# A vision tower in one launch: order of the rotary tiles, ScalarE copies for GpSimd, scan products read from PSUM, and the place of the V products

## The edit

In the rotary stage the tiles come in the order K0, Q0, Q1, K1, K2, Q2, Q3, K3 on three pairs of banks. K0 is made ahead of the query code. ACT copies the query code out of PSUM, one bank at a time, where DVE copied both. For three of the eight tiles ACT copies the tile to SBUF and POOL multiplies the copy by the cosine, in place. The content tiles have banks of their own, the last of them behind the last rotary tile. The weights wkar are loaded first, with a semaphore that is shared with an earlier use. The last scores of the first group stand ahead of the second and third V products.

In the scan stage the list of states whose lower product DVE makes goes from 3, 7, 11, 14, 15 to 4, 9, 13, 15. For those states (but 15) the upper half is scanned first, the lower scan writes over its own input row in PSUM, and DVE's product reads it there, one scan later; PE broadcasts the row after next only behind that product. Both scans of state 15 write to PSUM.

```diff
-        BY_POOL = (0, 1, 2, 4, 5, 6, 8, 9, 10, 12, 13)
+        BY_POOL = tuple(n for n in range(NS) if n not in (4, 9, 13, 15))
+        IB = [PS[:, 2 * q:2 + 2 * q, :].rearrange("p b n -> p (b n)")[:, 0:NT] for q in range(2)]
+        HALF_OF = [(0, 1) if n in BY_POOL or n == NS - 1 else (1, 0) for n in range(NS)]
...
-        ROPE_TILE, CONTENT_TILE = (0, 1, 4, 5, 6, 7, 10, 11), (2, 8)
+        Q, K = 0, 1
+        ROPE_OF = ((K, 0), (Q, 0), (Q, 1), (K, 1), (K, 2), (Q, 2), (Q, 3), (K, 3))
+        ROPE_BANK, CONTENT_BANK = (2, 6, 4, 2, 6, 4, 6, 4), (0, 2, 0, 2)
...
             for k in range(7):
+                if k in COS_BY_POOL:
+                    i = COS_BY_POOL.index(k)
+                    pool.wait_ge(rrms_qc_ready, 1 + 2 + i + 1)
+                    x = rt[:, k % 4, 0, :].rearrange("p (b t) -> p b t", t=T)
+                    nc.gpsimd.tensor_tensor(x, x, rope_table(k, 0).broadcast_to([P, 16, T]), ALU.mult).then_inc(cos_made, 1)
+                    pool.wait_ge(cos_made, WKAR_IN + i + 1)
                 pool.wait_ge(rope_turned, 2 * k + 2)
...
+            for n in range(2):
+                act.wait_ge(kvq_mm, NTILE + 1 + n)
+                nc.scalar.copy(qc[:, half(n)], PS[:, 4 + n, 0:HALF]).then_inc(rrms_qc_ready, 1)
...
+            def keep_rope(k):
+                act.wait_ge(rope_turned, 2 * k + 1)
+                nc.scalar.copy(rt[:, k % 4, 0, :].rearrange("p (b n) -> p b n", b=2),
+                               PS[:, ROPE_BANK[k]:ROPE_BANK[k] + 2, 0:HALF]).then_inc(rrms_qc_ready, 1)
+
+            keep_rope(1)
+            keep_rope(3)
             for p in range(2):
                 for side in range(2):
-                    tile = CONTENT_TILE[p] + side
-                    act.wait_ge(rope_mm, tile + 1)
-                    src = PS[:, 2 * (tile % 4):2 * (tile % 4) + 2, 0:HALF]
+                    tile = 2 * p + side
+                    if tile == 1:
+                        keep_rope(5)
+                    act.wait_ge(content_mm, EMBEDDED + tile + 1)
+                    src = PS[:, CONTENT_BANK[tile]:CONTENT_BANK[tile] + 2, 0:HALF]
...
-            dve.wait_ge(kvq_mm, NTILE + 1)
-            nc.vector.tensor_copy(qc.rearrange("p (b n) -> p b n", b=2), PS[:, 2:4, 0:HALF]).then_inc(rrms_qc_ready, 1)
...
                 rope_product(k, 1).then_inc(rope_turned, 1)
-                rope_product(k, 0).then_inc(rope_read, 1)
+                if k not in COS_BY_POOL:
+                    rope_product(k, 0).then_inc(rope_read, 1)
...
+            def own_product(n, scans):
+                rows_landed(dve, n)
+                dve.wait_ge(scanned, scans)
+                dve.wait_ge(hc_used, n - 2)
+                nc.vector.tensor_tensor(hc[:, n % 3, :], IB[n % 2 if n < NS - 1 else 0], cb[:, n % CROWS, :],
+                                        ALU.mult).then_inc(hc_ready, 1)
+
             for n in range(1, NS):
                 dve.wait_ge(ib_mm, n + 2)
-                for c in range(2):
-                    k = 2 * n + c
+                for at, c in enumerate(HALF_OF[n]):
+                    k = 2 * n + at
                     dve.wait_ge(barA_ready, k + 1)
-                    if n >= STATES and c:
-                        dve.wait_ge(hcp_ready, n - STATES + 1)
-                    elif n >= STATES:
-                        low_product(dve, n - STATES)
-                    nc.vector.tensor_tensor_scan(hs[:, n % STATES, c, :], barA[:, k % BA, :], IB[n % 2], 0.0, ALU.mult, ALU.add).then_inc(scanned, 1)
-                    if n not in BY_POOL and c == (n < NS - 1):
-                        rows_landed(dve, n)
-                        dve.wait_ge(scanned, 2 * n + 1)
-                        if n >= 3:
-                            dve.wait_ge(hc_used, n - 2)
-                        nc.vector.tensor_tensor(hc[:, n % 3, :], hs[:, n % STATES, 0, :], cb[:, n % CROWS, :],
-                                                ALU.mult).then_inc(hc_ready, 1)
+                    if n == NS - 1:
+                        to = IB[c]
+                        dve.wait_ge(scanned, k)
+                    elif n in BY_POOL or c:
+                        to = hs[:, n % STATES, c, :]
+                        if n >= STATES and c:
+                            dve.wait_ge(hcp_ready, n - STATES + 1)
+                        elif n >= STATES:
+                            low_product(dve, n - STATES)
+                    else:
+                        to = IB[n % 2]
+                    nc.vector.tensor_tensor_scan(to, barA[:, k % BA, :], IB[n % 2], 0.0, ALU.mult, ALU.add).then_inc(scanned, 1)
+                    if at == 0 and n - 1 > 0 and n - 1 not in BY_POOL:
+                        own_product(n - 1, 2 * n)
+                    if at == 0 and n == NS - 1:
+                        own_product(n, 2 * n + 1)
...
+            pe.wait_ge(wkar_in, WKAR_IN)
+            rope_tile(0)
+            for n in range(2):
+                for c in range(2):
+                    last = mm(PS[:, 4 + n, 0:HALF], wq[:, c, :], xT[:, c, half(n)], start=c == 0, stop=c == 1)
+                last.then_inc(kvq_mm, 1)
...
+            rope_tile(1)
+            rope_tile(2)
+            tile_read(0)
+            rope_tile(3)
+            pe.wait_ge(kvrow_kvn_ready, NTILE + 1)
+            content_tile(0)
+            tile_read(1)
+            rope_tile(4)
+            tile_read(2)
+            rope_tile(5)
+            tile_read(3)
+            pe.wait_ge(dve_zeroed, 3)
+            content_tile(1)
+            pe.wait_ge(kvrow_kvn_ready, CONTENT_READ + 1)
+            content_tile(2)
+            tile_read(4)
+            rope_tile(6)
+            tile_read(5)
+            rope_tile(7)
+            pe.wait_ge(kvrow_kvn_ready, CONTENT_READ + 2)
+            content_tile(3)
...
-            pe.wait_ge(rope_read, 7)
-            make_v(0)
             pe.wait_ge(rope_done, 6)
             scores_of(0, 2)
-            make_v(1)
-            pe.wait_ge(rope_read, 8)
-            make_v(2)
+            tile_read(6)
+            make_v(0)
             pe.wait_ge(rope_done, 7)
             pe.wait_ge(rope_turned, 17)
             scores_of(0, 3).then_inc(s_mm, 1)
+            make_v(1)
+            tile_read(7)
+            make_v(2)
...
                 pe.wait_ge(scanned, 2 * n - 2)
-                broadcast(2 * (n % 2), inp3, n, ib_mm)
+                if n - 2 not in BY_POOL:
+                    low_product(pe, n - 2)
+                broadcast(inp3, n)
```

More of the change, by code:

```diff
@@ L311, in vit_tower @@
         rope_turned = sem("rope_turned")
+        wkar_in, content_mm = pos_in, embed_mm
+        WKAR_IN, EMBEDDED = 4 * 16, NTILE
+        cos_made = wkar_in
+        COS_BY_POOL = (1, 3, 5)
         v_mm, v_ready, pool_zeroed = sem("v_mm"), sem("v_ready"), sem("pool_zeroed")
@@ L445, in _ @@
             sp.wait_ge(embed_mm, NTILE)
-            for dst, name in ((wqa, "wqa"), (wqb, "wqb"), (w0flat[:, 2304:2304 + 2 * T + 2], "ropeq"), (wkar, "wkar")):
+            sp.dma_start(wkar, A["wkar"]).then_inc(wkar_in, 16)
+            for dst, name in ((wqa, "wqa"), (w0flat[:, 2304:2304 + 2 * T + 2], "ropeq"), (wqb, "wqb")):
                 sp.dma_start(dst, A[name]).then_inc(attn2_in, 16)
@@ L460, in _ @@
             sp.dma_start(w0dn[:, SHARED], A["w0dn"][0]).then_inc(dn_in[SHARED], 16)
-            sp.wait_ge(rope_mm, 12)
+            sp.wait_ge(rope_mm, 8)
+            sp.wait_ge(content_mm, EMBEDDED + 4)
             sp.dma_start(w0up[:, SHARED], A["w0up"][0]).then_inc(up_in[SHARED], 16)
@@ L571, in _, with rope_table, kv_of @@
             sp.wait_ge(out_done, 16 * NTILE)
-        ROPE_TILE, CONTENT_TILE = (0, 1, 4, 5, 6, 7, 10, 11), (2, 8)
+        Q, K = 0, 1
+        ROPE_OF = ((K, 0), (Q, 0), (Q, 1), (K, 1), (K, 2), (Q, 2), (Q, 3), (K, 3))
+        ROPE_BANK, CONTENT_BANK = (2, 6, 4, 2, 6, 4, 6, 4), (0, 2, 0, 2)
         CONTENT_READ = NTILE + 1
-        KV_BANK = (0, 6, 7, 5, 1)
+        KV_AT = ((0, 0), (6, 0), (7, 0), (1, 0), (0, R_KV))
         WO_BANK = (6, 6, 6, 0, 1)
-        V_BANK = (4, 5, 7)
+        V_BANK = (7, 4, 5)
+        def rope_table(k, j):
+            return (ropet if ROPE_OF[k][0] == K else ropeq)[:, j, :].unsqueeze(1)
+        def kv_of(t):
+            bank, at = KV_AT[t]
+            return PS[:, bank, at:at + R_KV]
         def score_bank(g, j):
@@ L587, in _ @@
             for k in range(7):
+                if k in COS_BY_POOL:
[4 more added lines that the diff above has]
+                    pool.wait_ge(cos_made, WKAR_IN + i + 1)
                 pool.wait_ge(rope_turned, 2 * k + 2)
-                nc.gpsimd.tensor_tensor(qk[:, k % 2, k // 2, 0, :], rt[:, k % 4, 0, :], rt[:, k % 4, 1, :],
+                nc.gpsimd.tensor_tensor(qk[:, ROPE_OF[k][0], ROPE_OF[k][1], 0, :], rt[:, k % 4, 0, :], rt[:, k % 4, 1, :],
                                         ALU.add).then_inc(rope_done, 1)
@@ L666, in _ @@
                                             ALU.mult).then_inc(hcg_ready, 1)
```

(83 more changed lines are left out.)

## The program it belongs to

```python
# attention: 16 heads; content part of 16, rotary part of 32 per head
kv_c = x @ W_kv                                   # 256 -> 64, then RMS norm and g_kv
q_c = x @ W_q                                     # 256 -> 128, the "query code"
k_content = heads(kv_c @ W_kdec, 16); v = heads(kv_c @ W_vdec, 16)
q_content = heads(q_c @ W_qdec, 16)
k_rope = heads(x @ W_krope, 32)                   # straight from x
q_rope = heads(q_c @ W_qrope, 32)                 # from the query code
# rope(y) = y * cos + rotate_half(y) * sin
q = concat(q_content, rope(q_rope)); k = concat(k_content, rope(k_rope))
scores = q k^T / sqrt(48), causal softmax, times v, times W_o

# scan over the tokens t of each image: 256 channels d, 16 states n
h[d, n] = exp(dt[t, d] * A[d, n]) * h[d, n] + inp_term[t, n]
y[t, d] = sum_n h[d, n] * C[t, n] + Dp[d] * u[t, d]
```

## The kernel as it stood

| quantity | before |
|---|---|
| time, median of 3 runs | 404.78 us (403.87 to 405.51) |
| the profiled execution's own time | 403.67 us |
| its span | 402.0 us |
| PE busy | 379.5 us (94%) |
| DVE busy | 249.6 us (62%) |
| ACT busy | 145.6 us (36%) |
| POOL busy | 148.8 us (37%) |
| granted TensorE clock, mean | 0.996 |
| 30 whole-row scans on DVE | 38.9 us, mean 1360 ns |
| 15 products of the upper half on POOL | 22.5 us, mean 1512 ns |
| 136 identity passes of PE in the scan stage | 37.8 us, mean 422 ns |

### One profiled run, no edit

The page is one execution under the profiler, slowest core; times in us unless marked ns, Lnnn a source line. Parts: engine busy times, 40 slices in busy tenths (PEclk is TensorE's granted clock), DMA queues, the critical chain, the costliest instruction groups (busy, mean ns, idle before and its releaser), DMA issues. The chain is left out here.

```text
span 402.0 us, 8240 instructions
## 1 busy us (share of the span) xinstructions
PE 379.5 (94%) x2711; PEld 297.2 (74%) x2711; DVE 249.6 (62%) x637; ACT 145.6 (36%) x367; POOL 148.8 (37%) x123
## 2 busy tenths in 40 slices
PE   8989979879999999999999999969999999999994
PEld 5767647667789999999886476546666787788863
DVE  1749777856961122221356999997879765666546
ACT  1051377884421111122207965551600133323310
POOL 3005435440047200100570189971000276755550
PEclk9999999999999999999999999999999999999998
DMA  7655492001059878784342143320104777977564
GB/s 242 219 151 183 108 377 95 2 3 62 2 159 391 312 272 292 265 278 144 97 129 91 50 156 118 110 78 2 61 4 121 241 209 200 260 201 188 99 155 132
DMA packets 32464, 62.88 MB, mean 156 GB/s; under 512 B 6606, under 2 KB 20285, under 8 KB 30125
## 3 DMA queue, kind: packets, MB, share of 16 engines
q1 hardware_dynamic: 26861, 51.14, 38.6%
q0 software_dynamic: 5280, 11.03, 11.8%
q10 hardware_dynamic: 288, 0.26, 0.2%
HBM read 49.80 MB, written 12.63 MB: 155 GB/s over the span
## 5 line engine op out<-in xcount | busy, mean ns | idle before, releaser
L2124 PE MATMUL PS<-xT,w1s 128*128 128x384 f32 (+2 forms) x192 | 53.0, 417 | 0.0
L2124 PEld LDWEIGHTS PS<-xT,w1s 128*128 128x128 f32 x192 | 33.1, 190 | 12.1 <-issue 0.4
L679 POOL DMA_INDIRECT scratch<-xg,idx_nxt x18 | 17.9, 995 | 60.2 <-DVE idx_nxt L1556 39.6
L1384 DVE TENSOR_TENSOR_SCAN scratch<-scratch,PS 128x592 f32<-128x592 f32 x30 | 38.9, 1360 | 0.0
L2034 PE MATMUL PS<-scratch,ident 128*128 128x384 f32 (+1 forms) x136 | 37.8, 422 | 0.7 <-POOL scratch L670 0.7
L1971 PE MATMUL PS<-scratch,w0dn 128*128 128x144 f32 (+1 forms) x256 | 37.0, 298 | 0.0
L1960 PE MATMUL PS<-scratch,w0up 128*128 128x144 f32 (+1 forms) x256 | 36.7, 296 | 0.0
L849 ACT ACTIVATE scratch<-PS 128x288 f32<-128x288 f32 (+1 forms) x32 | 13.8, 431 | 60.6 <-PE PS L1960 60.6
L1960 PEld LDWEIGHTS PS<-scratch,w0up 128*128 128x128 f32 x256 | 34.7, 190 | 0.2 <-DVE scratch L1266 0.2
L1971 PEld LDWEIGHTS PS<-scratch,w0dn 128*128 128x128 f32 x256 | 34.7, 190 | 0.2
L2034 PEld LDWEIGHTS PS<-scratch,ident 128*128 128x128 f32 x136 | 24.1, 190 | 11.9 <-POOL scratch L670 1.0
(11 more groups left out here) (346 smaller groups left out, 745.3 us busy)
## 6 DMA issues: line engine op xcount, KB each, us to landing
w0dn<-in_w0dn SPq DMA_DIRECT2D x9, 1024.0 KB, 6.3
w0up<-in_w0up SPq DMA_DIRECT2D x9, 1024.0 KB, 6.5
w0dn<-in_w SPq DMA_DIRECT2D x16, 384.0 KB, 3.8
scratch<-rows_c SPq DMA_DIRECT2D x14, 296.0 KB, 3.3
w1s<-in_w SPq DMA_DIRECT2D x14, 256.0 KB, 3.2
by_expert<-zeros SPq DMA_DIRECT2D x1, 1920.0 KB, 11.5
w1s<-in_w SPq DMA_DIRECT2D x14, 128.0 KB, 3.8
w0up<-in_patchesT SPq DMA_DIRECT2D x6, 296.0 KB, 4.5
```

The lines of the kernel that those rows point to most:

```text
L679: nc.gpsimd.indirect_dma_start(xe1[:, half, q, :], None, xg, bass.IndirectOffsetOnAxis(ap=idx_nxt[:, q:q + 1], axis=0)).then_inc(xe1_in[q] ...
L1384: nc.vector.tensor_tensor_scan(hs[:, n % STATES, c, :], barA[:, k % BA, :], IB[n % 2], 0.0, ALU.mult, ALU.add).then_inc(scanned, 1)
L2124: last = mm(PS[:, (2 * n if bank is None else bank) + j, 0:width], w1s[:, s, w:w + F1], xT[:, c, c0:c0 + width], start=c == 0, stop=c == 1)
```

## Expected

The prediction took hand-offs between engines to bound the rotary stage, and PE to become the scan's bound. From 404.78 us it took 0.4 (rotary) and 0.8 (scan), giving about 403.5 us, range 401.2 to 405.3.

## On the chip

The edit saved 0.58% of the run time.

The change takes 402.43 us (median of 21 runs; 404.41 us for the kernel before beside them). The medians differ by 1.98 us. The ratio on record is 0.9942, with a 95% interval of 0.9924 to 0.9961, which of 404.41 us is a saving of 2.35 us (1.6 to 3.1).

A forecast was written before the change was run, and what follows sets the result against it.

The forecast's parts named there:

- A head start in the rotary stage that is nearly all given back: Rotary stage: DVE starts near 27.7 instead of 29.92, but the second tile's product near 31.7, against 32.0 before.
- Three cosine products off DVE bring its last add from 48.16 to about 47.0: Rotary stage: three products of 0.72 us leave DVE, which then waits for PE's eleven tiles; last add near 47.0.
- The last content tile ends PE's work at 44.4; then PE waits about 1.2 us for ScalarE, and the first scores end 0.8 us earlier: Rotary stage's end: ScalarE must read the last content tile before masks; PE idles 1.2 us, scores end 0.8 us earlier.
- Of this 0.4 us lasts, since the V products still lie ahead of the next group's scores on PE: After the first scores: two V products (2.0 us) still precede PE's next scores, so about 0.4 us of gain lasts.
- DVE ends the scan some 3 us earlier, PE becomes the bound at the end, 0.8 us lasts: Scan: DVE's products fall from 7.2 to 3.0 us; last broadcast near 268.5, then 8.4 us of PE passes; 0.8 lasts.
- The strongest way to slower, 405.8 us: three broadcasts held behind DVE's products make the scans wait 0.95 us each: Scan: broadcasts held behind DVE's products delay scans 0.95 us and the rotary gain vanishes, about 405.8 us; slower: chance 0.11.
- The most likely outcome: Whole kernel: time within 0.5% of the kernel before, chance 0.56; faster by over 0.5% had 0.33, slower 0.11.

## Review

### Why the time came out as it did

**The cause.** Two stages got shorter. The scan stage, from DVE's first scan to its copy of the last sums, takes 48.79 us instead of 50.20 wherever the clock stayed at 1.0 (three traces), so 1.41 us less, because DVE's products no longer wait for GpSimd. The stage from PE's first product with wkv to its first router product takes 0.95 us less (72.97; 73.92), and its gain comes from moving two V products behind the last scores: with that one move alone it takes 1.85 us less.

1.41 and 0.95 are 2.36 us, beside 2.35 by the ratio. That they agree so closely is partly luck: the interval of the ratio is 1.6 to 3.1 us, and the medians differ by 1.98. At the end of the kernel the addition is not shown. In one job the scan's edits alone took 402.49 us (ratio 0.992 to 0.997 to the kernel before), the rotary edits alone 403.78 (0.9946 to 1.0015), and the whole change 402.42, hardly less than the scan's edits alone. The granted clock of those runs differed too (medians 0.997 with the scan's edits alone, 0.994 for the whole change, 0.991 for the kernel before), so these times don't say how much of each part lasts.

**In the scan it is the place of DVE's operand.** The kernel before lets DVE multiply a state in SBUF by a row in SBUF, and five of these products took 7.2 us in sum, one of them 3.00. In the change four take 3.0, as one operand comes from PSUM and GpSimd does not hold them up. With the change's order and list but the operand in SBUF, one product took 4.60 us, PE waited 5.03 us for it, and the kernel took 407.03 us against 402.42. (The operand from PSUM with the old list of states was not run.) The Trainium skill, "SBUF — State Buffer", section "Who interferes with whom", says that a DVE instruction with two SBUF inputs contends with a GpSimd instruction that reads SBUF, by an exclusive lock, and that issue order decides who blocks. The traces agree, with 0.75 us from PSUM and 4.60 us from SBUF while GpSimd worked; the wait can be longer than one instruction, as this product waited for three GpSimd products.

**The steps of the prediction, 403.5 us.**

- *A head start in the rotary stage that is nearly all given back.* Right: the second tile's product starts at 31.42, where 31.7 was foretold and 32.01 was before.
- *Three cosine products off DVE bring its last add from 48.16 to about 47.0.* DVE's add did come earlier (46.49), but hardly through them. With all cosine products back on DVE it ends 0.38 us later and the maxima come 0.14 us later, counted from PE's first product with wkv. The rest is left to the stage's other edits (order, head start, the query code copied by ScalarE), which no run separates.
- *The last content tile ends PE's work at 44.4; then PE waits about 1.2 us for ScalarE, and the first scores end 0.8 us earlier.* The tile ended at 44.34, as foretold, but the wait was 0.74 us, and masks and scores then took 3.96 us (45.08 to 49.04), 0.4 us less than the forecast end leaves for them. The scores ended 1.73 us earlier; the maxima behind them came 1.64 us earlier, counted from the first product with wkv.
- *Of this 0.4 us lasts, since the V products still lie ahead of the next group's scores on PE.* This step failed. 0.95 us lasted, and PE was not what held the rest: its next scores began 1.71 us earlier too (52.94; 54.65 before). What was lost was lost on ScalarE. Its 1.28 us table load stands behind the copy of the first V product, which the change makes later (48.55; 47.65 before), so the exponentials start 1.40 us after the first maxima begin; before, and with only the V products moved, it was 0.65 us. The load's length agrees with the Trainium skill, "ScalarE: Activation LUTs", section "What ACT_TABLE_LOAD costs" (about 1283 ns). That an earlier load would win the 0.75 us back is read from the trace; it wasn't tried.
- *DVE ends the scan some 3 us earlier, PE becomes the bound at the end, 0.8 us lasts.* The mechanism was right, the term too small. Where the clock stayed at 1.0, DVE's last scan ends 45.14 us after its first begins (48.15 before), 3.0 us earlier, and DVE then waits 2.78 us for PE's passes (1.17 before). The 32 passes of PE do follow the last broadcast without a gap, but they had had one of about 0.2 us before, where the prediction read none, and the broadcast came 1.24 us earlier from the first scan on, not 0.9. 1.41 us it is.
- *The strongest way to slower, 405.8 us: three broadcasts held behind DVE's products make the scans wait 0.95 us each.* It did not come: with the clock at 1.0 the scans follow the three products without a wait. With the operand in SBUF a scan did wait 1.03 us for a broadcast, and the kernel took 407.03. How 405.8 us follows from three waits of 0.95 us, which are 2.85, the prediction doesn't say.

So the time lay within the range for reasons that were half right. The sum was 1.2 us in place of 2.35, about 0.6 us short in each stage. The most likely outcome was put within 0.5% of the kernel before; the ratio came out 0.58% below it (0.39 to 0.76).

**The clock.** Six of the eight traces have a stretch of three to four microseconds, or longer, with the granted clock at 0.5 (1.2 GHz) inside the two stages or between them; which one it hits differs from execution to execution. In the scan stage of the change it cost 1.6 us (50.40 against 48.79), and between router and scan 1.2 us (132.13 against 130.95 in two traces of the change). Not every such difference is the clock's: with all cosine products on DVE the same way took 131.39 us with no stretch in it. In the trace of the rotary edits alone such a stretch took back the 0.95 us gained at the router. It does not explain why their times (403.78 us, ratio 0.9946 to 1.0015) can't be told from the kernel before: the granted clock of these runs was no lower than the kernel's before (medians 0.9925 and 0.991), and a gain of 0.95 us, ratio 0.9977, lies within that interval. Whether the earlier arrival makes the stretch near 98 us likelier stays open.

### What to carry to other kernels

When DVE and GpSimd share elementwise work, look at where DVE's operands lie: a product of 0.75 us can take 4.6 us with both inputs in SBUF, and one operand left in PSUM avoids it. A product that another engine waits for should be of the second kind. Before work is moved to a third engine, look for the waits of the one that is relieved: here the 2.2 us taken off DVE only opened waits and were worth 0.14 us, while an edit of three lines in PE's order gained more by the router (1.85 us) than the whole rework of the stage (0.95).

### What the runs showed of the hardware

A DVE product with both inputs in SBUF can wait for more than one GpSimd instruction. In the kernel before, two took 1.10 and 1.56 us and got their turn between two GpSimd products that follow each other without a gap; a third waited for two of them (3.00 us). With only the V products moved one waited for three (3.70 us), and with the operand in SBUF too (4.60 us). Each ended 0.63 or 0.64 us after the GpSimd product that it had waited for. What decides how many go first is not shown.

A scan on DVE that writes over its own PSUM input takes what one into SBUF takes (1.37 to 1.40 us; 1.36 to 1.39 us into SBUF).

And one execution's trace is not a measure of a microsecond: the new scan differed by 1.6 us with the granted clock, and was equal to 0.01 us in three traces where it stayed at 1.0; the old scan differed by 0.24 us with the clock at 1.0 in both (50.20; 50.44).
